# Reordering the setup and p's low part in a graph-attention kernel on one core

## The chip, the core and the metric

The kernel runs on one core of a Trainium2 chip. Its five engines run side by side and wait for each other through semaphores: TensorE (PE in the rows) multiplies matrices, VectorE (DVE) and ScalarE (ACT) work element by element on SBUF and PSUM, GpSimd (POOL) works on SBUF only, and SyncE (SP) issues most of the transfers. PEld is TensorE's load of weights. The metric is device time in microseconds (us), the median of several runs. A profiled execution gives the rows below; its clock starts with the first instruction of the span.

## The reference

128 graphs of 128 nodes and 512 features. Cut to what matters:

```
output = einsum('bni,io->bno', x, weight)
q = einsum('bni,io->bno', x, wq);  k = einsum('bni,io->bno', x, wk)
alpha = einsum('bno,bmo->bnm', q, k)
alpha = maximum(alpha, 0) * (adj != 0)
alpha = softmax(alpha, axis=1)
x = layernorm(x + einsum('bnm,bmo->bno', alpha, output))      # over 512 features, eps 1e-5
```

All of it is float32.

## The kernel before

Graphs are taken two at a time, as 64 pairs. alpha is computed as x M x^T with M = wq wk^T, which the setup forms once. Every float32 operand of a matmul is split in a high part (a cast to the type that TensorE multiplies, on ACT) and a low part (whole less high, on DVE or POOL); a product is then three matmuls: high by high, high by low, low by high. Products of 512 by 512 matrices are cut in 2 by 2 blocks and done with seven block products instead of eight. Their names are those of the blocks: A11, A12, A22, S1, S2, S3, S4; the S are sums of blocks, which somebody has to form first (for x on POOL, for M and W in the setup).

For each pair there is a y (x times M, transposed; `y_...` names, tile `yt`), a v (x times W beside y, which gives x W and alpha in one go; `v_...` names, tile `vt`), the softmax (`masked`, `neg_max`, `expd`, `row_inv`, then `p_hi` and `p_lo`), the attention product `attend` (p times v, L494), the residual sum and the layer norm. Line 279 is the matmul of all y and v products, line 862 is DVE's subtraction `low` for all low parts, line 1184 is POOL's, line 865 DVE's addition `add`.

A loop body treats four pairs, one in each `half(r, k)`. In half k TensorE interleaves v of pair k and y of pair k + 2, and puts `attend` of pair k - 1 in the middle of it. The other engines have their own `half(r, k)`, an order written out by hand. On DVE, half k begins with the row maximum of pair k - 1, sums for y and v, `divide` (`row_inv`), `v_rest_low` (v's low part, 128x768), then `x_lo_part` of pair k + 4 (the low part of one block of x, 128x256), then `p_low` of pair k - 1 (two instructions, L987), then sums of v (`v_u3_c22`) and y. ACT's `p_high` (L655) is what `p_low` needs. In even halves POOL runs `keep` (the adjacency mask) and one `x_lo_part` at that time.

The setup has its own order. SP brings the transposed wq and wk, the first pairs' x (`raw`), and W (`w_raw`, one transfer), and later adj. TensorE runs 16 matmuls on zeros, then the 48 matmuls of M (L503) into four banks, each of which counts up `m_done`. ACT casts the parts of W (`w_hi_pair`), copies M's blocks out (`mt`, `m_hi_pair`); DVE forms the low parts and sums. Pairs 0 and 1 use eight products instead of seven: `first_step` does their y (256 rows at once, 128x512 matmuls), `first_half(0)` and `first_half(1)` their v, interleaved with y of pairs 2 and 3. `first_y`, `first_v_c22`, `first_v_c11` and `first_v_c12_c21` take the results out, on ACT (high) and DVE (low); they count up `first_y_hi`, `first_y_lo`, `first_v_hi` and `first_v_lo`. POOL forms the sums of x for pairs 2 and 3, then the four sums of W (`wt`, L1281 to L1289), then x's for pair 4, and W's low parts (`wr_lo`, `wy_lo`). The later tiles lie over the setup's: `adj_in` over the end of `wt`.

Of the kernel before, what the change touches and what calls it, by code (L numbers as in the profile page):

```python
# [13 lines left out]
P = 128  # L14
# [21 lines left out]
def graph_attention_layernorm(nc, xt, x, adjt, w, wqt, wkt, out):  # L36
# [10 lines left out]
    with ctx:  # L47
# [42 lines left out]
        x_in += [sb(f"x_in{s}", [P, 2, d]) for s in range(2, 4)]  # L90
        adj_in = [sb(f"adj_in{s}", [P, 2, nodes], I32) for s in range(2)]
# [4 lines left out]
        p_hi, p_lo = sb("p_hi", [P, 2, nodes], F32R), sb("p_lo", [P, 2, nodes], F32R)  # L96
# [41 lines left out]
        w_loaded = sem("w_loaded")  # L138
# [61 lines left out]
        def _(sp):  # L200
# [50 lines left out]
            half(-1, 2)  # L251
# [21 lines left out]
        def _(pe):  # L273
# [59 lines left out]
            def first_half(k):  # L333
# [40 lines left out]
                y(S3, y_b, 0)  # L374
                whole_v(A22, A22, slot, v_c[:, with_alpha], True)
# [16 lines left out]
            def half(r, k):  # L392
# [107 lines left out]
            def m_products(o, i):  # L500
                c = slice(i * P, (i + 1) * P)
                for n, (a, b) in enumerate([(wq_hi, wk_hi), (wq_hi, wk_lo), (wq_lo, wk_hi)]):
                    last = nc.tensor.matmul(m_bank[i], a[:, o, c], b[:, o, :], start=o == n == 0,  # L503
                                            stop=o == chunks - 1 and n == 2)
                return last


            for o in range(2):
                pe.wait_ge(wqk_split, 2 * (o + 1))
                for i in range(chunks):  # L510
                    m_products(o, i)
            for i in range(chunks):
                for o in range(2, chunks):
                    if i == 0:
                        pe.wait_ge(wqk_split, 2 * (o + 1))
                    last = m_products(o, i)
                last.then_inc(m_done, 1)
# [16 lines left out]
        def _(act):  # L534
# [250 lines left out]
            m_hi_sum(S1, 1)  # L785

            x_hi_a11(0, 2)
            x_hi_a11(0, 3)
            m_hi_sum(S2, 2)
# [9 lines left out]
            first_y(1, 0, c11_c21)  # L799
            x_hi_a2(0, 3)  # L800
            first_y(1, 1, c12_c22)
# [3 lines left out]
            act.wait_ge(wt_done, 4)  # L805
            nc.scalar.copy(wr_hi[:, 0:2, :, :], wt[:, 2:4, :, :]).then_inc(wt_hi_done, 1)
# [3 lines left out]
            y_c11(0, 2)  # L810
            nc.scalar.copy(wr_hi[:, S4 - S2, :, :], block_of(w_raw, 2, 2)).then_inc(w_hi_done, 1)
            first_v_c11(0)
# [6 lines left out]
            w_t_hi(S1)  # L819
            x_hi_a11(0, 5)  # L820
            p_high(0, 0)
# [38 lines left out]
        def _(dve):  # L860
# [147 lines left out]
            def half(r, k):  # L1008
# [91 lines left out]

            c11_c21, c12_c22 = slice(A11, S1 + 1, S1 - A11), slice(A12, A22 + 1)
# [8 lines left out]
            w_lo_pair(slice(A11, S1 + 1, S1 - A11), 1)  # L1110
            w_lo_pair(slice(A12, A22 + 1), 2)
# [34 lines left out]
            dve.wait_ge(w_hi_done, 3)  # L1146
            low(wr_lo[:, S4 - S2, :, :], block_of(w_raw, 2, 2), wr_hi[:, S4 - S2, :, :]).then_inc(w_split, 1)
# [14 lines left out]
            first_v_c11(1)  # L1162
            first_v_c12_c21(1)
# [18 lines left out]
        def _(pool):  # L1182
# [114 lines left out]
            cols = slice(P, P + HALF)  # L1297
            for k, nth in ((S1, 2), (A22, 3)):

                if k == A22:  # L1300
                    half(0, 1)
                pool.wait_ge(wt_hi_done, nth)
                low(wy_lo[:, k, :, cols], wt[:, k - A22, :, :], wy_hi[:, k, :, cols]).then_inc(wt_split, 1)
            for k in range(2, 4):
# [53 lines left out]
```

## Time and profile before

| what | us |
|---|---|
| median of 3 runs | 866.44 (866.34 to 866.47) |
| the profiled execution's own time | 866.36 |
| its span, first to last instruction | 864.6 |
| TensorE's matmuls busy | 842.7 (97%) |
| DVE busy | 726.8 (84%) |
| ACT busy | 629.4 (73%) |
| POOL busy | 619.7 (72%) |

Matmuls overlap: one begins before the one ahead of it has ended, so a busy share of 97% doesn't mean that each runs at its peak rate. A time in the text like 299.87 is a point of the span.

### The profile page before, as it was taken

The page shows a single profiled execution, that of the slowest core. Times are in us where ns is not written, and L with a number is a line of the kernel's source. Part 1 is how long each engine was busy: PE and PEld are TensorE (multiplying, and loading weights), DVE is VectorE, ACT ScalarE, POOL GpSimd, SP SyncE. Part 2 cuts the span into 40 slices and gives each one's busy share as a digit, 9 for nine tenths or more (in the row PEclk, how much of TensorE's full clock was granted, in tenths as well). Part 3 has the DMA queues.
Part 4 walks back from the last instruction along what each step waited for, and adds up shares of the span by engine and source line. Part 5 has one row for each costly group of instructions (what it writes and reads, how often), then busy time and mean ns, then how long its engine had stood idle before and what let it go on. Part 6 is the DMA issues. An engine that isn't in the chain of part 4 may idle for free.

```text
span 864.6 us, 19898 instructions
## 1 busy us (share of the span) xinstructions
PE 842.7 (97%) x5800; PEld 808.5 (94%) x5800; DVE 726.8 (84%) x1802; ACT 629.4 (73%) x1647; POOL 619.7 (72%) x699
## 2 busy tenths in 40 slices
PE   8999999999999999999999999999999999999994
PEld 5889999999999999999999999999999999999994
DVE  6978888888888888888888888888888888888874
ACT  6557867777767777777777777777777777877766
POOL 1888777778777778777777777777777777777441
PEclk9999999999999999999999999999999999999997
DMA  7124343444343344343344343334343344344223
GB/s 274 53 82 161 115 150 113 128 134 158 109 151 115 128 127 158 109 154 117 123 127 158 111 156 125 112 127 158 117 150 125 111 130 155 128 140 129 85 81 123
DMA packets 54585, 112.52 MB, mean 130 GB/s; under 512 B 4256, under 2 KB 12448, under 8 KB 54432
## 3 DMA queue, kind: packets, MB, share of 16 engines
q1 hardware_dynamic: 54272, 111.69, 39.7%
q10 hardware_dynamic: 288, 0.52, 0.2%
q8 instruction: 12, 0.20, 0.1%
q14 instruction: 13, 0.11, 0.0%
HBM read 78.64 MB, written 33.55 MB: 130 GB/s over the span
## 4 chain that ended last, share of the span: by engine, by line
PE 78%; DVE 7%; issue 5%; ACT 5%; POOL 3%; DMA 2%; SPq 0%; ACTq 0%; DVEq 0%; POOLq 0%
PE banks L279 67%; PE banks L494 11%; DVE v_lo L862 3%; ACT expd L645 3%; DVE p_lo L987 2%; DMA wkt_raw<-in_wkt 1%; DMA wqt_raw<-in_xt 1%; POOL wr_lo L1184 0%; DVE row_inv L981 0%; ACT xo_hi L547 0%; ACT squares L666 0%; DMA adj_in<-in_adjt 0%; POOL wt L1289 0%; DVE xo_lo L862 0%; SPq L235 0%
## 5 line engine op out<-in xcount | busy, mean ns | idle before, releaser
L279 PE MATMUL banks<-xo_hi,m_hi 128*128 128x256 f32 (+1 forms) x884 | 250.1, 283 | 1.2 <-DVE m_lo L862 1.2
L279 PE MATMUL banks<-xo_hi,m_lo 128*128 128x256 f32 (+1 forms) x884 | 250.1, 283 | 0.0
L279 PE MATMUL banks<-xo_lo,m_hi 128*128 128x256 f32 (+1 forms) x884 | 250.0, 283 | 0.0
L279 PE MATMUL banks<-wy_hi,xo_hi 128*128 128x384 f32 (+1 forms) x528 | 177.8, 337 | 3.2 <-DVE wy_lo L862 1.6
L1184 POOL TENSOR_TENSOR wy_lo<-yt,wy_hi 128x384 fp32r<-128x384 f32 (+2 forms) x93 | 95.3, 1024 | 115.1 <-ACT wy_hi L612 73.6
L279 PE MATMUL banks<-wy_hi,xo_lo 128*128 128x384 f32 (+1 forms) x528 | 177.5, 336 | 0.0
L279 PE MATMUL banks<-wy_lo,xo_hi 128*128 128x384 f32 (+1 forms) x528 | 176.8, 335 | 0.0
L279 PEld LDWEIGHTS banks<-xo_hi,m_hi 128*128 128x128 f32 x884 | 166.6, 188 | 4.3 <-issue 1.6
L1184 POOL TENSOR_TENSOR xo_lo<-raw,xo_hi 128x768 fp32r<-128x768 f32 x120 | 168.3, 1402 | 0.0
L279 PEld LDWEIGHTS banks<-xo_hi,m_lo 128*128 128x128 f32 x884 | 166.3, 188 | 0.6
L279 PEld LDWEIGHTS banks<-xo_lo,m_hi 128*128 128x128 f32 x884 | 166.2, 188 | 0.7
L865 DVE TENSOR_TENSOR vt<-banks,vt 128x256 f32<-128x256 f32 x310 | 129.7, 419 | 33.8 <-PE banks L279 30.5
L865 DVE TENSOR_TENSOR yt<-banks,yt 128x256 f32<-128x256 f32 x310 | 129.6, 418 | 24.3 <-ACT yt L580 15.0
L1243 POOL TENSOR_TENSOR rstd<-var_eps,minus_half 128x2 f32<-128x2 f32 x63 | 45.3, 719 | 90.8 <-DVE var_eps L1005 90.8
L674 ACT ACTIVATE x_in<-x_in,offset,rstd 128x512 f32<-128x512 f32 x126 | 96.0, 810 | 18.8 <-POOL offset L1245 18.8
L279 PEld LDWEIGHTS banks<-wy_hi,xo_hi 128*128 128x128 f32 x528 | 99.2, 188 | 6.7 <-issue 3.8
L279 PE MATMUL banks<-wr_lo,xo_hi 128*128 128x256 f32 x372 | 104.6, 281 | 0.0
L279 PE MATMUL banks<-wr_hi,xo_lo 128*128 128x256 f32 x372 | 104.5, 281 | 0.0
L279 PE MATMUL banks<-wr_hi,xo_hi 128*128 128x256 f32 x372 | 104.2, 280 | 0.0
L279 PEld LDWEIGHTS banks<-wy_lo,xo_hi 128*128 128x128 f32 x528 | 99.1, 188 | 2.7
L279 PEld LDWEIGHTS banks<-wy_hi,xo_lo 128*128 128x128 f32 x528 | 99.1, 188 | 0.0
L862 DVE TENSOR_TENSOR xo_lo<-raw,xo_hi 128x256 fp32r<-128x256 f32 (+1 forms) x126 | 92.1, 733 | 1.6 <-ACT xo_hi L547 1.2
(121 smaller groups left out, 1911.4 us busy)
## 6 DMA issues: line engine op xcount, KB each, us to landing
x_in<-in_x SPq DMA_DIRECT2D x64, 512.0 KB, 4.1
out_y<-x_in SPq DMA_DIRECT2D x63, 512.0 KB, 3.0
raw<-in_xt SPq DMA_DIRECT2D x62, 512.0 KB, 3.4
adj_in<-in_adjt SPq DMA_DIRECT2D x64, 128.0 KB, 2.1
wqt_raw<-in_wqt SPq DMA_DIRECT2D x4, 256.0 KB, 5.2
w_raw<-in_w SPq DMA_DIRECT2D x1, 1024.0 KB, 10.4
wkt_raw<-in_wkt ACTq DMA_DIRECT2D x2, 256.0 KB, 4.4
wkt_raw<-in_wkt SPq DMA_DIRECT2D x2, 256.0 KB, 6.8
```

The costliest lines, as they stand in the source:

```text
L279: last = nc.tensor.matmul(to, lt[:, c, :], rt[:, c, :], start=opens and c == n == 0, stop=c == 1 and n == 2, skip_group_check=not opens)
L494: last = nc.tensor.matmul(attended[b], p[:, b, :], v[:, cols], start=n == 0, stop=n == 2)
L645: last = nc.scalar.activation(expd[:, b, :], masked[:, b, :], ACT.Exp, bias=neg_max[:, b:b + 1], accum_out=row_sum[:, b:b + 1])
L674: last = nc.scalar.activation(x_in[s][:, b, :], x_in[s][:, b, :], ACT.Identity, bias=offset[t][:, b:b + 1], scale=rstd[t][:, b:b + 1])
L862: return nc.vector.tensor_tensor(lo, whole, hi.bitcast(F32), ALU.subtract)
L865: return nc.vector.tensor_tensor(to, one, other, ALU.add)
L987: last = nc.vector.scalar_tensor_tensor(out=p_lo[:, b, :], in0=expd[:, b, :], scalar=row_inv[:, b:b + 1], in1=p_hi[:, b, :].bitcast(F32), ...
L1184: return nc.gpsimd.tensor_tensor(lo, whole, hi.bitcast(F32), ALU.subtract)
L1243: nc.gpsimd.tensor_tensor(rstd[t][:, :], var_eps[t][:, :], minus_half[:, :], ALU.pow).then_inc(rstd_done, 1)
```

## The change

- SP: W comes in two transfers of half its size, one ahead of and one behind the x of pairs 2 and 3; adj's first transfer is issued right behind them, no longer behind `wt_split`.
- SBUF: `p_hi` and `p_lo` lie ahead of `adj_in`, so that they, and not `adj_in`, cover the end of `wt`.
- TensorE: M's high products of a chunk come first and wait for the casts alone; the products with low parts follow. Three waits are moved: the first v asks for one of W's two low parts and asks for the second later; half(0, 2) starts with one of the first pairs' last low parts still open and asks for it ahead of its second v product.
- ACT: M's copies and casts stand ahead of W's casts, which are pulled apart; further pieces of the setup change places.
- DVE: W's low parts stand behind M's and are pulled apart; three low parts of W's sums (`w_t_lo`) move here from POOL; further pieces change places. In every half `p_low` stands ahead of the first `x_lo_part`.
- POOL: x's sums for pair 4 and the first `keep` stand ahead of W's sums, which wait for the end of the first y (`first_y_done`); W's low parts are gone; x's low parts of pair 4 wait for DVE's of pairs 2 and 3.

The diff, cut to its core:

```diff
@@ sync
-            sp.dma_start(w_raw[:, :, :], w).then_inc(w_loaded, 16)
+            load_w(0)
             sp.wait_ge(wqk_split, 2 * chunks)
             for k in range(2, 4):
                 sp.wait_ge(raw_loaded[k % 2], 16)
                 load_raw(0, k)
+            load_w(1)
+            half(-1, 2)
...
-            sp.wait_ge(wt_split, 1)
-            half(-1, 2)
@@ tensor
                 y(A11, y_a, 1, opens=True)
                 if k == 0:
-                    pe.wait_ge(w_split, 2)
+                    pe.wait_ge(w_split, 1)
                     pe.wait_ge(first_y_lo, 3)
...
                 y(S3, y_b, 0)
+                if k == 0:
+                    pe.wait_ge(w_split, 2)
                 whole_v(A22, A22, slot, v_c[:, with_alpha], True)
...
-                        pe.wait_ge(first_v_lo, 3 * FIRST)
+                        pe.wait_ge(first_v_lo, 3 * FIRST - 1)
...
+                        pe.wait_ge(first_v_lo, 3 * FIRST)
                         pe.wait_ge(wt_split, 1)
                     v_product(S2, slot, s, v_b, opens=True)
...
             for o in range(2):
+                pe.wait_ge(wqk_hi_done, 2 * (o + 1))
+                for i in range(chunks):
+                    m_product(wq_hi, wk_hi, o, i, first=o == 0)
                 pe.wait_ge(wqk_split, 2 * (o + 1))
                 for i in range(chunks):
-                    m_products(o, i)
+                    m_product(wq_lo, wk_hi, o, i)
+                    m_product(wq_hi, wk_lo, o, i)
@@ scalar
-            act.wait_ge(w_loaded, 16)
-            w_hi_pair(slice(A11, S1 + 1, S1 - A11), 1)
-            w_hi_pair(slice(A12, A22 + 1), 2)
             act.wait_ge(m_done, 2)
             nc.scalar.copy(mt[:, S3 - A22, :, :], m_block(1, 2)).then_inc(m_copied, 1)
             m_hi_pair(slice(A11, S3 + 1, S3 - A11), 1)
             m_hi_pair(slice(A12, S4 + 1, S4 - A12), 2)
-            m_hi_sum(S1, 1)
+            act.wait_ge(w_loaded[0], 16)
+            w_hi_pair(slice(A11, S1 + 1, S1 - A11), 1)
...
             x_hi_s123(0, 3)
+            act.wait_ge(w_loaded[1], 16)
+            w_hi_pair(slice(A12, A22 + 1), 2)
             m_hi_sum(A22, 3)
@@ vector, half(r, k)
                     v_rest_low(r, k - 1)
+                if there(r, k - 1):
+                    p_low(r, k - 1)
                 if there(r, k + 4):
                     x_lo_part(r, k + 4, A11, A12, 1, x_lo_a)
-                if there(r, k - 1):
-                    p_low(r, k - 1)
@@ vector, setup
             def first_v_c22(q):
...
+                dve.wait_ge(x_lo_s[q], 2)
+                dve.wait_ge(x_lo_a[q], 2)
...
+            def w_t_lo(lo, t0, t1, hi, nth):
+                dve.wait_ge(wt_hi_done, nth)
+                whole = wt[:, t0, :, :] if t1 == t0 + 1 else wt[:, t0:t1, :, :]
+                low(lo, whole, hi).then_inc(wt_split, 1)
...
-            w_lo_pair(slice(A11, S1 + 1, S1 - A11), 1)
-            w_lo_pair(slice(A12, A22 + 1), 2)
             m_lo_of(A11, m_block(1, 1), 1)
...
             m_sum(m_t2, m_block(2, 2), mt[:, m_t1, :, :])
-            m_lo_of(S1, mt[:, m_t1, :, :], 3)
+            w_lo_pair(slice(A11, S1 + 1, S1 - A11), 1)
...
+            first_y(0, 0, c11_c21)
             m_lo_of(S2, mt[:, m_t2, :, :], 4)
...
             first_y(1, 0, c11_c21)
+            m_lo_of(S1, mt[:, m_t1, :, :], 3)
+            first_y(1, 1, c12_c22)
             m_lo_of(S3, mt[:, m_t3, :, :], 6)
-            first_y(1, 1, c12_c22)
+            y_u2_add(0, 2)
+            w_lo_pair(slice(A12, A22 + 1), 2)
             x_lo_part(0, 2, A12, S1, 3, x_lo_a)
             x_lo_part(0, 3, A12, S1, 3, x_lo_a)
-            y_u2_add(0, 2)
             m_lo_of(A22, mt[:, m_t4, :, :], 5)
+            y_u3_c22(0, 2)
             x_lo_part(0, 2, S4, S4 + 1, 4, x_lo_s)
             x_lo_part(0, 3, S4, S4 + 1, 4, x_lo_s)
-            y_u3_c22(0, 2)
...
             first_v_c11(0)
-            dve.wait_ge(w_hi_done, 3)
-            low(wr_lo[:, S4 - S2, :, :], block_of(w_raw, 2, 2), wr_hi[:, S4 - S2, :, :]).then_inc(w_split, 1)
+            w_t_lo(wr_lo[:, 0:2, :, :], 2, 4, wr_hi[:, 0:2, :, :], 1)
             first_v_c12_c21(0)
@@ gpsimd, setup
-            pool.wait_ge(w_loaded, 16)
+            s1_s3(0, 4)
+            s2_s4(0, 4)
+            edges_here(0, 0)
+            keep(0, 0)
+            pool.wait_ge(half_set, 1)
+            pool.wait_ge(first_y_done, WHOLE)
+            for h in range(2):
+                pool.wait_ge(w_loaded[h], 16)
             nc.gpsimd.tensor_tensor(wt[:, 1, :, :], block_of(w_raw, 1, 2), block_of(w_raw, 1, 1), ALU.subtract
                                     ).then_inc(wt_done, 1)
...
-            s1_s3(0, 4)
-            s2_s4(0, 4)
-            pool.wait_ge(half_set, 1)
-            pool.wait_ge(wt_hi_done, 1)
-            low(wr_lo[:, 0:2, :, :], wt[:, 2:4, :, :], wr_hi[:, 0:2, :, :]).then_inc(wt_split, 1)
-            half(0, 0)
...
+            s1_s3(0, 5)
+            s2_s4(0, 5)
+            for pp in range(2):
+                pool.wait_ge(x_lo_s[pp], 2)
+            x_lo_part(0, 4, S1, S4, 2)
+            x_lo_part(0, 4, S4, S4 + 1, 4)
+            for k in range(1, 4):
                 half(0, k)
```

## Rows read from the trace of the kernel before

**Rows 1.** The page: busy time of each engine, share of the span, instructions.

```profile
PE 842.7 (97%) x5800; PEld 808.5 (94%) x5800; DVE 726.8 (84%) x1802; ACT 629.4 (73%) x1647; POOL 619.7 (72%) x699
```

**Rows 2.** TensorE's waits, whole run: line and releaser: us in total, times, longest.

```profile
PE banks L494 <- DVE p_lo L987: 9.0, 28, 4.2
```

**Rows 3.** Timeline of an even half: start, us, engine, line, operation, [idle before, releaser].

```profile
297.87 0.94 DVE L862 TENSOR_TENSOR v_lo<-vt,v_hi 128x768 fp32r<-128x768 f32 x1
298.72 0.97 DVE L862 TENSOR_TENSOR xo_lo<-raw,xo_hi 128x256 fp32r<-128x256 f32 x1
299.61 0.60 DVE L987 SCALAR_TENSOR_TENSOR p_lo<-expd,row_inv,p_hi 128x128 fp32r<-128x128 f32 x2
300.14 0.87 DVE L865 TENSOR_TENSOR vt<-banks,vt 128x256 f32<-128x256 f32 x2
...
298.07 0.69 ACT L655 ACTIVATE p_hi<-expd,row_inv 128x128 fp32r<-128x128 f32 x2 [0.17 <-DVE row_inv L981]
...
298.23 1.18 POOL L1184 TENSOR_TENSOR xo_lo<-raw,xo_hi 128x256 fp32r<-128x256 f32 x1
302.19 1.86 POOL L1184 TENSOR_TENSOR xo_lo<-raw,xo_hi 128x768 fp32r<-128x768 f32 x1
...
299.75 0.28 PE L279 MATMUL banks<-xo_lo,m_hi 128*128 128x256 f32 x1
299.87 0.28 PE L279 MATMUL banks<-xo_hi,m_lo 128*128 128x256 f32 x1
300.35 0.49 PE L494 MATMUL banks<-v_hi,p_hi 128*128 128x512 f32 x1 [0.19 <-DVE p_lo L987]
300.68 0.39 PE L494 MATMUL banks<-v_lo,p_hi 128*128 128x512 f32 x1
300.91 0.39 PE L494 MATMUL banks<-v_hi,p_lo 128*128 128x512 f32 x1
```

**Rows 4.** Timeline of the odd half behind it, DVE and TensorE.

```profile
310.33 0.61 DVE L987 SCALAR_TENSOR_TENSOR p_lo<-expd,row_inv,p_hi 128x128 fp32r<-128x128 f32 x2
...
313.12 0.40 PE L494 MATMUL banks<-v_hi,p_hi 128*128 128x512 f32 x1
```

**Rows 5.** Timeline of the even half of pair 60, which loads no x.

```profile
813.62 0.94 DVE L862 TENSOR_TENSOR v_lo<-vt,v_hi 128x768 fp32r<-128x768 f32 x1
814.47 1.09 DVE L987 SCALAR_TENSOR_TENSOR p_lo<-expd,row_inv,p_hi 128x128 fp32r<-128x128 f32 x2
...
814.38 0.78 POOL L1184 TENSOR_TENSOR xo_lo<-raw,xo_hi 128x256 fp32r<-128x256 f32 x1
```

**Rows 6.** Timeline of TensorE in the setup, around its three stops.

```profile
17.67 0.39 PE L503 MATMUL banks<-wk_lo,wq_hi 128*128 128x512 f32 x1
17.90 0.39 PE L503 MATMUL banks<-wk_hi,wq_lo 128*128 128x512 f32 x1
19.52 0.47 PE L279 MATMUL banks<-xo_hi,m_hi 128*128 128x512 f32 x1 [1.24 <-DVE m_lo L862]
...
32.95 0.41 PE L279 MATMUL banks<-wy_hi,xo_hi 128*128 128x384 f32 x1 [1.58 <-DVE wy_lo L862]
...
59.64 0.41 PE L279 MATMUL banks<-wy_hi,xo_hi 128*128 128x384 f32 x1 [1.45 <-issue]
```

**Rows 7.** Timeline of DVE and POOL in the setup, two neighbours.

```profile
34.53 1.22 DVE L862 TENSOR_TENSOR xo_lo<-wkt_raw,xo_hi 128x512 fp32r<-128x512 f32 x1
...
33.98 1.23 POOL L1196 TENSOR_TENSOR raw<-raw 128x256 f32<-128x256 f32 x1
```

**Rows 8.** Timeline of ACT in the setup: W's casts and M's.

```profile
15.26 2.00 ACT L734 CAST wy_hi<-w_raw 128x1024 fp32r<-128x1024 f32 x2 [0.72 <-DMA w_raw<-in_w]
...
17.63 1.93 ACT L740 CAST m_hi<-banks 128x1024 fp32r<-128x1024 f32 x2
```

**Rows 9.** Groups by form, whole run: count, busy us, mean ns, idle before.

```profile
L1184 POOL TENSOR_TENSOR wy_lo<-yt,wy_hi 128x512 fp32r<-128x512 f32 x31 | 40.1, 1295 | 9.7 <-ACT wy_hi L603 7.7
L862 DVE TENSOR_TENSOR wy_lo<-w_raw,wy_hi 128x1024 fp32r<-128x1024 f32 x2 | 2.4, 1224 | 1.0 <-ACT wy_hi L734 1.0
```

More of the change, by code:

```diff
@@ L90, in graph_attention_layernorm @@
         x_in += [sb(f"x_in{s}", [P, 2, d]) for s in range(2, 4)]
+        p_hi, p_lo = sb("p_hi", [P, 2, nodes], F32R), sb("p_lo", [P, 2, nodes], F32R)
         adj_in = [sb(f"adj_in{s}", [P, 2, nodes], I32) for s in range(2)]
@@ L95, in graph_attention_layernorm @@
         expd = sb("expd", [P, 2, nodes])
-        p_hi, p_lo = sb("p_hi", [P, 2, nodes], F32R), sb("p_lo", [P, 2, nodes], F32R)
         banks = ctx.enter_context(nc.psum_tensor("banks", [P, 8, BANK], F32))
@@ L137, in graph_attention_layernorm @@
         wqk_loaded = [sem(f"wqk_loaded{o}") for o in range(chunks)]
-        w_loaded = sem("w_loaded")
+        w_loaded = [sem(f"w_loaded{h}") for h in range(2)]
         raw_loaded = [sem(f"raw_loaded{s}") for s in range(2)]
@@ L237, in _, with load_w @@
                     sp.dma_start(wkt_raw[:, o, :], wkt[:, o, :]).then_inc(wqk_loaded[o], 16)
+            def load_w(h):
+                sp.dma_start(w_raw[:, 2 * h:2 * h + 2, :], w[:, 2 * h:2 * h + 2, :]).then_inc(w_loaded[h], 16)
             for k in range(2):
                 load_raw(0, k)
-            sp.dma_start(w_raw[:, :, :], w).then_inc(w_loaded, 16)
+            load_w(0)
             sp.wait_ge(wqk_split, 2 * chunks)
@@ L499, in _, with m_product @@
                 nc.tensor.matmul(bank[2], zeros[:, 0:P], zeros[:, :], start=True, stop=True)
[L500 to L505, printed above, removed]
+            def m_product(a, b, o, i, first=False, last=False):
+                return nc.tensor.matmul(m_bank[i], a[:, o, i * P:(i + 1) * P], b[:, o, :], start=first, stop=last)
             for o in range(2):
+                pe.wait_ge(wqk_hi_done, 2 * (o + 1))
+                for i in range(chunks):
+                    m_product(wq_hi, wk_hi, o, i, first=o == 0)
                 pe.wait_ge(wqk_split, 2 * (o + 1))
                 for i in range(chunks):
-                    m_products(o, i)
+                    m_product(wq_lo, wk_hi, o, i)
+                    m_product(wq_hi, wk_lo, o, i)
             for i in range(chunks):
@@ L514, in _ @@
                     if i == 0:
+                        pe.wait_ge(wqk_hi_done, 2 * (o + 1))
+                    m_product(wq_hi, wk_hi, o, i)
+                for o in range(2, chunks):
+                    if i == 0:
                         pe.wait_ge(wqk_split, 2 * (o + 1))
-                    last = m_products(o, i)
+                    m_product(wq_lo, wk_hi, o, i)
+                    last = m_product(wq_hi, wk_lo, o, i, last=o == chunks - 1)
                 last.then_inc(m_done, 1)
@@ L784, in _ @@
             m_hi_pair(slice(A12, S4 + 1, S4 - A12), 2)
-            m_hi_sum(S1, 1)
+            act.wait_ge(w_loaded[0], 16)
+            w_hi_pair(slice(A11, S1 + 1, S1 - A11), 1)
             x_hi_a11(0, 2)
             x_hi_a11(0, 3)
+            m_hi_sum(S1, 1)
             m_hi_sum(S2, 2)
@@ L799, in _ @@
             first_y(1, 0, c11_c21)
+            x_hi_a2(0, 2)
+            first_y(1, 1, c12_c22)
             x_hi_a2(0, 3)
-            first_y(1, 1, c12_c22)
             y_s1_copy(0, 2)
@@ L810, in _ @@
             y_c11(0, 2)
+            act.wait_ge(wt_done, 4)
+            nc.scalar.copy(wr_hi[:, 0:2, :, :], wt[:, 2:4, :, :]).then_inc(wt_hi_done, 1)
+            first_v_c11(0)
             nc.scalar.copy(wr_hi[:, S4 - S2, :, :], block_of(w_raw, 2, 2)).then_inc(w_hi_done, 1)
-            first_v_c11(0)
             first_v_c12_c21(0)
@@ L819, in _ @@
             w_t_hi(S1)
+            p_high(0, 0)
             x_hi_a11(0, 5)
-            p_high(0, 0)
             y_hi_first_slot(0, 2)
@@ L1099, in first_v_c12_c21 @@
                 low(v_lo[q][:, HALF:3 * HALF], v_b, v_hi[q][:, HALF:3 * HALF]).then_inc(first_v_lo, 1)
+            w_cols = slice(P, P + HALF)
+            def w_t_lo(lo, t0, t1, hi, nth):
+                dve.wait_ge(wt_hi_done, nth)
+                whole = wt[:, t0, :, :] if t1 == t0 + 1 else wt[:, t0:t1, :, :]
+                low(lo, whole, hi).then_inc(wt_split, 1)
             c11_c21, c12_c22 = slice(A11, S1 + 1, S1 - A11), slice(A12, A22 + 1)
@@ L1123, in _ @@
             m_sum(m_t3, m_block(2, 2), mt[:, m_t3, :, :])
+            first_y(0, 0, c11_c21)
             m_lo_of(S2, mt[:, m_t2, :, :], 4)
-            first_y(0, 0, c11_c21)
+            first_y(0, 1, c12_c22)
             x_lo_part(0, 2, A11, A12, 1, x_lo_a)
             x_lo_part(0, 3, A11, A12, 1, x_lo_a)
-            first_y(0, 1, c12_c22)
             x_lo_part(0, 2, S1, S4, 2, x_lo_s)
@@ L1131, in _ @@
             first_y(1, 0, c11_c21)
+            m_lo_of(S1, mt[:, m_t1, :, :], 3)
+            first_y(1, 1, c12_c22)
             m_lo_of(S3, mt[:, m_t3, :, :], 6)
-            first_y(1, 1, c12_c22)
+            y_u2_add(0, 2)
+            w_lo_pair(slice(A12, A22 + 1), 2)
             x_lo_part(0, 2, A12, S1, 3, x_lo_a)
             x_lo_part(0, 3, A12, S1, 3, x_lo_a)
-            y_u2_add(0, 2)
             m_lo_of(A22, mt[:, m_t4, :, :], 5)
+            y_u3_c22(0, 2)
             x_lo_part(0, 2, S4, S4 + 1, 4, x_lo_s)
             x_lo_part(0, 3, S4, S4 + 1, 4, x_lo_s)
-            y_u3_c22(0, 2)
             first_v_c22(0)
@@ L1150, in _ @@
             y_c12_add(0, 2)
-            x_lo_part(0, 4, A12, S1, 3, x_lo_a)
+            dve.wait_ge(w_hi_done, 3)
+            low(wr_lo[:, S4 - S2, :, :], block_of(w_raw, 2, 2), wr_hi[:, S4 - S2, :, :]).then_inc(w_split, 1)
             y_u2_add(0, 3)
             divide(0, 0)
+            x_lo_part(0, 4, A12, S1, 3, x_lo_a)
+            p_low(0, 0)
+            w_t_lo(wy_lo[:, S1, :, w_cols], 1, 2, wy_hi[:, S1, :, w_cols], 2)
             x_lo_part(0, 5, A11, A12, 1, x_lo_a)
-            p_low(0, 0)
             y_u3_c22(0, 3)
@@ L1162, in _ @@
             first_v_c11(1)
+            w_t_lo(wy_lo[:, A22, :, w_cols], 0, 1, wy_hi[:, A22, :, w_cols], 3)
             first_v_c12_c21(1)
@@ L1290, in _ @@
                                     ).then_inc(wt_done, 1)
-            s1_s3(0, 4)
-            s2_s4(0, 4)
-            pool.wait_ge(half_set, 1)
-            pool.wait_ge(wt_hi_done, 1)
-            low(wr_lo[:, 0:2, :, :], wt[:, 2:4, :, :], wr_hi[:, 0:2, :, :]).then_inc(wt_split, 1)
-            half(0, 0)
[L1297 to L1304, printed above, removed]
+            s1_s3(0, 5)
[5 more added lines that the diff above has]
+            for k in range(1, 4):
                 half(0, k)
```

3 lines of the change are left out of this document (removed).

## Prediction

> **What bounds the kernel now.** I read the page first: TensorE's matmuls are busy for 97% of the span [rows 1], so time can only be won where TensorE stands still, and each such place has to be found. Next came the waits of TensorE. Apart from the start, four kinds are left: one on M's low part, one on yT's low part, one without a named releaser (these three are in the setup), and one on p's low part that returns with every second pair [rows 2, 6]. Last came the timelines around each of them.
>
> The recurring one is worth most. 28 waits for p_lo add up to 9.0 us, of which one, the last pair's, is 4.2 [rows 2]; the 27 others come to 0.18 each, and all but one of them stand in the long middle of the run, in every second pair. The wait as printed is too small, because matmuls overlap. In [rows 3] the last matmul before p starts at 299.87 and its kind follows one another every 0.12, so p's could start at 299.99; it starts at 300.35: 0.36 lost, and about 0.34 over the others. Its successor comes 0.33 later, where attend matmuls else follow every 0.23: another 0.10, since the weights are only loaded after the wait. So a pass of two pairs loses about 0.44. Why p is late: on DVE v's low part ends at 298.81, then x's low part of four pairs ahead takes 0.97, then p_lo runs and ends at 300.21, and TensorE starts 0.13 later [rows 3]. The x_lo is four pairs early; nothing needs it then.
>
> **The change, part by part.**
>
> *p's low part ahead of x's.* Its input p_hi is done at 298.76 [rows 3], before v_lo ends, so in the even halves DVE doesn't wait for it. But p_lo now meets what x_lo met. A clean 128x256 subtraction would be far shorter than 0.97; POOL's own xo_lo runs 298.23 to 299.41, and x_lo ends 0.28 behind it [rows 3]. In the setup the same: a DVE x_lo begun at 34.53 lasts till 35.75, 0.54 behind a POOL subtraction that ended at 35.21 [rows 7]. So DVE and POOL operations on SBUF take turns. How long p_lo takes in that place is shown by the one even half whose x_lo is missing because no pair is left to load [rows 5]: v_lo ends at 814.56, POOL's xo_lo at 815.16, and p_lo, two instructions, takes 1.09 and ends at 815.56: 1.00 behind v_lo. In the loop it ends 1.40 behind v_lo (298.81 to 300.21). Saved: 0.40 of the 0.44. The rest is the weight load, which would need p about 0.05 earlier still. 26 of the printed waits stand behind an x_lo, and by the code the two even halves after them, pairs 55 and 57, do so too, if with less of a wait: I count 28, and 28 x 0.40 = 11.2, taken as 11.1. Bounds: 0.21 a pass if p_lo is held to POOL's end and then needs its whole 0.60 [rows 3] (5.9 in all), and 0.44 (12.3).
>
> The Trainium skill (SBUF — State Buffer, section "SBUF: two separate sides") says that the pair of ports which DVE shares with GpSimd is an exclusive lock, held for the whole instruction, and that a DVE operation with two SBUF inputs is fully blocked meanwhile. Taken to the letter that gives the lower bound, 0.21; the row of 814.47 shows p_lo only 0.40 behind POOL's end, part of its time overlapped, and I go by the row.
>
> In the odd halves nothing is won or lost: p_lo ends at 310.94 and TensorE starts on it at 313.12 [rows 4]. What goes behind p_lo is late by at most 0.6: x_lo, whose reader is a half away, and v's next sum, which in the even half now starts when it does today (300.14), since the same instructions stand ahead of it in another order. TensorE would ask for it after six attend matmuls of 0.23, at 301.4; its first part ends at about 300.6 [rows 3].
>
> *M's copies ahead of W's on ACT and DVE.* Today ACT casts W from 15.26 to 17.26 and only then copies M [rows 8]. M's matmuls follow one another every 0.228 and the last starts at 17.90 [rows 6], so the first two of its four blocks, six matmuls each, are done two blocks earlier, at about 15.6. With W's cast behind, m_hi starts at 16.1 instead of 17.63; TensorE starts the first yT 1.89 after m_hi's start (19.52 less 17.63), which gives 18.0, ahead of TensorE's own 18.13. Removed: 19.52 - 18.13 = 1.39. Putting M's high products first leaves its 48 matmuls and their end as they are, since they already run without a gap: 0.
>
> *W's sums wait for the first yT.* Today's stop before 32.95 (1.58 printed, 1.74 with the overlap) is for yT's low part, which stood behind x_lo's held up by POOL's sums of W [rows 6, 7]. With POOL quiet, it is there at about 29.5 where TensorE asks at 29.7. Removed: 1.74.
>
> *The relaxed wait on the last first-pair low part.* 1.45 printed before 59.64, 1.61 with the overlap [rows 6]. TensorE first does two products (six of 0.175 and six of 0.117, 1.75) before it needs that part. Removed: 1.61. The three make 4.74.
>
> *What it gives back.* W's four sums now start with the end of the first yT, at about 29.2, and W's low parts (one of 1024 columns, two of 512) move from POOL to DVE. On POOL a 512 operation takes 1.30, on DVE 1.22 for 1024 and about 0.68 for 512 clean, an estimate from the 1024's row [rows 9]; and they take turns. From 29.2 on, the queue alternates four sums, a POOL sum of x, and on DVE two m_lo, W's second low part and two x_lo: 4 x 1.25 and 0.6 on POOL, 4 x 0.55 and 1.1 on DVE, 8.9 in all, which ends at about 38.1 (an estimate). TensorE, the earlier gaps gone, asks for that second x_lo at 36.7. New stall: 1.45. Two smaller ones, by the same walk: 0.3 for M's S1 part, now behind S2's, and 0.24 where the first v's bank comes free behind W's 1024-column part. Together 2.0, and the setup's net is 2.7. Bounds: 4.7 if nothing collides, 1.0 if two more POOL operations get in between (1.3 each, less the 0.9 that TensorE has in hand by then).
>
> *At nothing:* W's transfer in two halves and adj's first transfer earlier. They are hidden behind M's matmuls and the first yT; if the second x pair were late by more than 5 us it would show at the first yT's successor. DVE's two added waits are on its own finished work.
>
> Sum, against this execution's own 866.36 (span 864.6 and 1.76 around it; the median of the runs shown is 0.08 higher): 866.36 - 11.1 - 2.7 = 852.56, said as 852.5.
>
> **The rivals.** 0.2% (1.7 us) is about what a measurement of this kernel can tell from no change.
>
> *p_lo held in full.* Gain 0.21 a pass: 866.4 - 5.9 - 2.7 = 857.8. For it: x_lo and p_lo both read SBUF twice. Against it: [rows 5]. 0.15. By that rule of the skill to the letter this would be the result.
>
> *Setup gains eaten.* DVE takes over 2.6 us of POOL's work just where it has little room; net 0, loop as forecast: 855.3. 0.07.
>
> *The stall moves.* Another wait of the even half, hidden by 0.36 today, ends last, and the loop stays at its pace: 863.7. TensorE shows no other wait in the loop [rows 2], but a hidden slack under 0.4 isn't printed. 0.08.
>
> *Slower.* x_lo, now behind p_lo, is overtaken by POOL's 1.86 operation [rows 3], and v's sum behind it is late by that. It has 0.7 in hand (300.6 and 0.13 against 301.4); over 1.1 late it eats p's gain, and at 1.86 TensorE loses 1.1 in place of 0.44: 28 x 0.7 = 20 less the setup's 2.7, 883. Against it: POOL's operation waits for a result that stands behind v's sum on DVE. 0.04.
>
> **How the numbers follow.** The forecast has 0.66, with its own range of 849 to 854.5 (setup 1.0 to 4.7, loop 10.4 to 12.3). Adding "setup gains eaten" (0.07) and the better half of "held in full" (0.08) gives 0.81 for 849 to 857.5. Faster: 0.66 + 0.15 + 0.07 + 0.05 of the moved stall = 0.93; same 0.03; slower 0.04.
>
> **What would show it.** In the loop: p_lo directly behind v_lo, about 1.1 long in even halves, TensorE's wait on it gone or below 0.05, and a pass of two pairs 0.4 shorter. In the setup: the first yT at about 18.1, no stop behind the first y of pair 2, and a new one of about 1.5 on an x_lo near 36.7. I'd be wrong if p_lo took turns twice, or if DVE fell behind in the setup by more than 2 us.

## The result and the profile after

The changed kernel takes 851.07 us (median of 4 runs, 850.94 to 851.64) against 866.46 for the kernel before in the same comparison (866.34 to 866.7): a ratio of 0.9822, 95% interval 0.981 to 0.9833. The forecast was 852.5. Its profiled span is 849.4.

I read three things in the trace of after: whether TensorE's waits for p are gone, how DVE and POOL take turns in the halves, and which stops are left in the setup. First the page's busy times and TensorE's waits over the whole run (us in total, times, longest):

```profile
PE 834.7 (98%) x5800; PEld 808.0 (95%) x5800; DVE 718.6 (85%) x1805; ACT 631.1 (74%) x1647; POOL 639.4 (75%) x696
```

```profile
PE banks L501 <- DVE p_lo L1000: 4.4, 2, 4.2
...
PE banks L283 <- DVE xo_lo L875: 0.8, 1, 0.8
PE banks L283 <- DVE v_lo L875: 0.7, 1, 0.7
PE banks L283 <- DVE yt L878: 0.3, 1, 0.3
```

Of the 28 waits for p [rows 2] the last pair's 4.2 and one of about 0.2 are left. The other three lines are stops in the setup, at other places than before [rows 6].

The gain can be split by the start of TensorE's attend products. The next two fences are the third attend and the last one, of before and of after:

```profile
80.59 0.39 PE L494 MATMUL banks<-v_hi,p_hi 128*128 128x512 f32 x1
...
854.75 0.80 PE L494 MATMUL banks<-v_hi,p_hi 128*128 128x512 f32 x1 [4.16 <-DVE p_lo L987]
```

```profile
77.87 0.39 PE L501 MATMUL banks<-v_hi,p_hi 128*128 128x512 f32 x1
...
839.53 0.79 PE L501 MATMUL banks<-v_hi,p_hi 128*128 128x512 f32 x1 [4.21 <-DVE p_lo L1000]
```

By the third attend after is 2.72 ahead, by the last one 15.22. So in these two profiles the setup gave 2.7 and the loop 12.5, where 2.7 and 11.1 were forecast. How much of the 2.7 belongs to the one execution is taken up below.

**The even half of after**, the timeline that answers to [rows 3]:

```profile
290.94 0.94 DVE L875 TENSOR_TENSOR v_lo<-vt,v_hi 128x768 fp32r<-128x768 f32 x1
...
291.31 1.17 POOL L1211 TENSOR_TENSOR xo_lo<-raw,xo_hi 128x256 fp32r<-128x256 f32 x1
291.87 1.02 DVE L1000 SCALAR_TENSOR_TENSOR p_lo<-expd,row_inv,p_hi 128x128 fp32r<-128x128 f32 x2
292.81 0.41 DVE L875 TENSOR_TENSOR xo_lo<-raw,xo_hi 128x256 fp32r<-128x256 f32 x1
293.14 0.87 DVE L878 TENSOR_TENSOR vt<-banks,vt 128x256 f32<-128x256 f32 x2
...
293.74 0.40 PE L501 MATMUL banks<-v_hi,p_hi 128*128 128x512 f32 x1
293.97 0.40 PE L501 MATMUL banks<-v_lo,p_hi 128*128 128x512 f32 x1
```

p_lo stands directly behind v_lo, meets POOL's subtraction and ends at 292.89, 1.01 behind v_lo's end (291.88). [rows 5] had led to 1.00. x_lo behind it now takes 0.41 where it took 0.97. TensorE takes p up at 293.74, 0.85 after it was done; in [rows 3], where it waited, it started 0.14 after, so some 0.7 is now in hand. The second matmul follows in 0.23: the weights were loaded in time. A pass of two pairs takes 25.38, 0.45 less than before.

By the new order alone p should have come 0.04 late, not 0.7 early. What else has changed on the way to it is in the odd half ahead, where the engines now take turns in another order. First before, then after, in such a half:

```profile
291.15 1.29 POOL L1184 TENSOR_TENSOR wy_lo<-yt,wy_hi 128x512 fp32r<-128x512 f32 x1 [0.16 <-ACT wy_hi L603]
...
291.51 1.21 DVE L906 TENSOR_TENSOR yt<-yt 128x256 f32<-128x256 f32 x1
```

```profile
284.34 0.29 DVE L958 SCALAR_TENSOR_TENSOR masked<-masked,kept 128x128 f32<-128x128 f32 x1
...
285.00 0.51 DVE L919 TENSOR_TENSOR yt<-yt 128x256 f32<-128x256 f32 x1
...
285.19 1.48 POOL L1211 TENSOR_TENSOR wy_lo<-yt,wy_hi 128x512 fp32r<-128x512 f32 x1
```

Before, POOL began first, and DVE's difference of y, 0.36 behind it, was held till POOL ended. After, DVE begins first by 0.19 and POOL is the one that is held. The mean of that DVE operation over its 31 instances fell from 1174 to 575 ns, while two of its neighbours about even out (DVE's low part of y 1242 to 986, its 512-column x_lo 798 to 1029): some 0.6 less on DVE ahead of p.

One pass of after ran with POOL's low part first, as before, and shows p without that help:

```profile
133.09 1.06 DVE L919 TENSOR_TENSOR yt<-yt 128x256 f32<-128x256 f32 x1
...
140.19 1.02 DVE L1000 SCALAR_TENSOR_TENSOR p_lo<-expd,row_inv,p_hi 128x128 fp32r<-128x128 f32 x2
...
141.39 0.44 PE L501 MATMUL banks<-v_hi,p_hi 128*128 128x512 f32 x1
141.67 0.40 PE L501 MATMUL banks<-v_lo,p_hi 128*128 128x512 f32 x1
```

The difference of y is held here (1.06), and p_lo is done at 141.21, only 0.18 before TensorE takes it up. TensorE doesn't stop for it, but the second matmul follows in 0.28 instead of 0.23: 0.05 is lost to the weights, about the 0.04 of the forecast. A small stop of 0.07 in the products ahead (at 137.62) comes with it.

**The setup of after**, TensorE's timeline, answering to [rows 6]:

```profile
17.32 0.39 PE L508 MATMUL banks<-wk_lo,wq_hi 128*128 128x512 f32 x1
17.55 0.39 PE L283 MATMUL banks<-xo_hi,m_hi 128*128 128x512 f32 x1
...
29.03 0.28 PE L283 MATMUL banks<-xo_hi,m_lo 128*128 128x256 f32 x1
29.45 0.41 PE L283 MATMUL banks<-wy_hi,xo_hi 128*128 128x384 f32 x1
...
36.27 0.34 PE L283 MATMUL banks<-wy_hi,xo_lo 128*128 128x384 f32 x1
37.42 0.39 PE L283 MATMUL banks<-xo_hi,m_hi 128*128 128x256 f32 x1 [0.82 <-DVE xo_lo L875]
...
44.53 0.28 PE L283 MATMUL banks<-xo_hi,m_lo 128*128 128x256 f32 x1
45.47 0.38 PE L283 MATMUL banks<-wy_hi,xo_hi 128*128 128x256 f32 x1 [0.66 <-DVE v_lo L875]
...
60.53 0.34 PE L283 MATMUL banks<-wy_hi,xo_lo 128*128 128x384 f32 x1
61.13 0.39 PE L283 MATMUL banks<-xo_hi,m_hi 128*128 128x256 f32 x1 [0.27 <-DVE yt L878]
```

The first yT follows M's last matmul in 0.23: no stop. The stop of [rows 6] at 59.64 is gone too, and the one at 32.95 is down to 0.30, at 29.45. The others, each less one matmul's normal spacing: 0.98 at 37.42, 0.82 at 45.47, 0.43 at 61.13, one of 0.16 at 30.73, and 0.1 each for the weights behind all five: 3.2 in all, where 2.0 were forecast.

### The profile page after: what moved, and what is told of

The parts are those of the page before. It is cut to its first block, busy times and chain, and to the rows that moved or that the text cites. A ratio compares the mean times of both kernels' runs of the same rounds, so it can differ in the third digit from the quotient of the medians.

```text
span 849.4 us, 19904 instructions
## 1 busy us (share of the span) xinstructions
PE 834.7 (98%) x5800; PEld 808.0 (95%) x5800; DVE 718.6 (85%) x1805; ACT 631.1 (74%) x1647; POOL 639.4 (75%) x696
## 4 chain that ended last, share of the span: by engine, by line
PE 93%; DVE 4%; ACT 1%; issue 1%; POOL 0%; POOLq 0%; DVEq 0%; ACTq 0%
PE banks L283 81%; PE banks L501 10%; PE banks L508 1%; DVE xo_lo L875 1%; DVE wy_lo L875 1%; PE banks L506 1%; DVE m_lo L875 1%; DVE yt L878 0%; ACT squares L678 0%; DVE v_lo L875 0%; DVE mt L1075 0%; ACT expd L657 0%; ACT p_hi L667 0%; DVE x_in L1011 0%; DVE wr_lo L875 0%
## 5 line engine op out<-in xcount | busy, mean ns | idle before, releaser
L1211 POOL TENSOR_TENSOR wy_lo<-yt,wy_hi 128x384 fp32r<-128x384 f32 (+2 forms) x93 | 101.3, 1089 | 70.4 <-ACT wy_hi L607 37.8
L875 DVE TENSOR_TENSOR xo_lo<-raw,xo_hi 128x256 fp32r<-128x256 f32 (+1 forms) x126 | 115.3, 917 | 0.4 <-ACT xo_hi L741 0.4
```

Of the source, the lines that this page charges most:

```text
L875: return nc.vector.tensor_tensor(lo, whole, hi.bitcast(F32), ALU.subtract)
L1211: return nc.gpsimd.tensor_tensor(lo, whole, hi.bitcast(F32), ALU.subtract)
```

## Experiments

**p's order alone.** On the kernel before:

```diff
@@ vector, half(r, k)
-                if there(r, k + 4):
-                    x_lo_part(r, k + 4, A11, A12, 1, x_lo_a)
                 if there(r, k - 1):
                     p_low(r, k - 1)
+                if there(r, k + 4):
+                    x_lo_part(r, k + 4, A11, A12, 1, x_lo_a)
```

> The kernel before with one edit: p_low ahead of the first x_lo_part in every half of DVE. Theory (the loop's gain is p's order alone, 0.44 a pass of two pairs, 28 passes): 854.1 us, 12.4 under the kernel before, TensorE's waits on p_lo gone but for the last two pairs, the setup's three stops as before. Rival (the wait only went because the setup shifted the engines against each other): 861 or more, with the printed waits on p_lo still there. Rival (p_lo is held to POOL's end in full): 860.5.

Measured: 853.89 (853.75 to 853.98), ratio 0.9855 (0.9839 to 0.9872), 12.4 under before. The waits for p are gone as in after. The setup comes out where it did before (the third attend starts at 80.63, before at 80.59), though in this execution its stops are shared out otherwise: 0.56, 0.52 and 1.45 are printed at the three places of [rows 6], and 0.89 ahead of the first v (at 47.07), where the profile of before has next to nothing (at 47.03). From the third attend to the last it takes 761.52, against 774.16 before and 761.66 in after. So the loop's whole gain is this one exchange, the new order of turns included: the mean of DVE's difference of y is 561 ns here.

```profile
L906 DVE TENSOR_TENSOR yt<-yt 128x256 f32<-128x256 f32 x31 | 17.4, 561 | 1.1
```

**The setup alone.** The same exchange undone in after:

```diff
@@ vector, half(r, k)
-                if there(r, k - 1):
-                    p_low(r, k - 1)
                 if there(r, k + 4):
                     x_lo_part(r, k + 4, A11, A12, 1, x_lo_a)
+                if there(r, k - 1):
+                    p_low(r, k - 1)
```

> The changed kernel with p_low put back behind x_lo_part. Theory: only the setup's share is left, 2.7 to 3.1 us under the kernel before, 863.4 to 863.8, with 26 or so waits on p_lo of 0.18 as before. Rival (setup and loop aren't additive, since a better phase in the setup shortens the loop's wait too): below 860.

Measured: 863.93 (863.49 to 864.29), ratio 0.9971 (0.996 to 0.9983), 2.3 under before; the waits for p are back at 8.7 in 27, and the difference of y takes 1178 ns again. 12.4 and 2.3 are 14.7; both together took 15.4 off. The rest of 0.7 is about as much as the runs of one kernel differ.

**Another way to p.** On the kernel before, with p_low left where it was, POOL's short x_lo_part goes ahead of `keep`, so that DVE's x_lo doesn't meet it:

```diff
@@ gpsimd, half(r, k)
-                if there(r, k):
-                    keep(r, k)
                 if j == 0 and there(r, k - 1) and there(r, k + 3):
                     x_lo_part(r, k + 3, S4, S4 + 1, 4)
+                if there(r, k):
+                    keep(r, k)
```

> The kernel before, DVE's order untouched; on POOL, in even halves, x_lo_part of the pair three ahead stands before keep and no longer behind it, so that POOL has done with it before DVE comes to its own x_lo. Theory (DVE's x_lo of 0.97 waits for POOL's turn on SBUF; its own work is 0.41): x_lo falls to about 0.41, p_lo ends 0.4 to 0.5 earlier, TensorE's wait on it goes and the time is 854 to 856. If keep, which reads SBUF once, holds DVE in the same way, x_lo stays near 0.7 and the time falls half as much. Rival (x_lo is slow there for its own sake and only DVE's order can help): 866.4, x_lo still 0.97.

Measured: 859.97 (859.14 to 860.28), ratio 0.9922 (0.9906 to 0.9939): 6.3 off, half of what p's order gave. The even half of this run:

```profile
295.96 0.74 POOL L1184 TENSOR_TENSOR xo_lo<-raw,xo_hi 128x256 fp32r<-128x256 f32 x1
296.68 1.86 POOL L1235 TENSOR_SCALAR kept<-adj_in 128x256 f32<-128x256 int32 x1
...
297.51 0.61 DVE L862 TENSOR_TENSOR xo_lo<-raw,xo_hi 128x256 fp32r<-128x256 f32 x1
298.05 0.60 DVE L987 SCALAR_TENSOR_TENSOR p_lo<-expd,row_inv,p_hi 128x128 fp32r<-128x128 f32 x2
...
298.79 0.49 PE L494 MATMUL banks<-v_hi,p_hi 128*128 128x512 f32 x1
299.12 0.40 PE L494 MATMUL banks<-v_lo,p_hi 128*128 128x512 f32 x1
```

Away from POOL's subtraction x_lo falls from 0.97 to 0.61, so it was the neighbour that made it long. It doesn't fall to the 0.41 of after, and `keep` beside it is itself held: its mean is 1633 ns, before 1096. p is done at 298.65 and the printed waits of the loop are gone but for the two at the end, yet the second attend matmul still follows in 0.33, not 0.23: the weights of p come just too late, 0.1 a pass and 2.5 in all. The rest of what is missing lies in 13 of the passes, where TensorE makes small stops in its y and v products, 0.25 to 0.35 a pass and 3.9 in all. They are those in which DVE's mask (`masked`, in the odd half) begins 0.01 to 0.03 behind POOL's second sum of x and takes 0.85 to 0.88; in the others it begins 0.3 behind, as in before, and only the weights are lost. The two sums make up the 6.4 by which this loop is longer than that of after (768.01 against 761.66). The difference of y takes 1117 ns: the odd half doesn't run in the order of after.

**The same edit on after** asks whether that is the price of the new order on POOL or only p's lateness.

```diff
@@ gpsimd, half(r, k)
-                if there(r, k):
-                    keep(r, k)
                 if j == 0 and there(r, k - 1) and there(r, k + 3):
                     x_lo_part(r, k + 3, S4, S4 + 1, 4)
+                if there(r, k):
+                    keep(r, k)
```

> The kernel after, with POOL's x_lo_part ahead of keep in every even half, the edit that gave 6.3 of 12.4 on the kernel before. It asks where the other half went. If the order of POOL's two operations costs something of its own in the odd halves (weights that come just in time, 0.1 each): slower than after by 3 to 6, 854 to 857, with spacings of 0.2 between the first two matmuls of y's products as there. If in that run p was still just late in even halves, and nothing else: p now has 0.85 in hand and the order doesn't matter, 851.1, within 0.4.

Measured: 853.07 (852.51 to 854.74), ratio 0.9846 (0.9833 to 0.986): 2.0 slower than after, less than the one expectation and more than the other. Five attend products come 0.3 to 0.5 later than after's pace has them, most of the others keep it within 0.02. The five are the passes in which DVE's mask begins 0.02 to 0.04 behind POOL's second sum of x. One of them:

```profile
412.25 0.74 POOL L1218 TENSOR_TENSOR raw<-raw 128x256 f32<-128x256 f32 x1
412.95 1.34 POOL L1211 TENSOR_TENSOR wy_lo<-yt,wy_hi 128x512 fp32r<-128x512 f32 x1
...
412.28 0.86 DVE L958 SCALAR_TENSOR_TENSOR masked<-masked,kept 128x128 f32<-128x128 f32 x1
...
413.51 1.06 DVE L919 TENSOR_TENSOR yt<-yt 128x256 f32<-128x256 f32 x1
```

DVE's mask comes 0.03 behind POOL's sum of x, takes 0.86, and with that the difference of y starts behind POOL's low part. In after the mask starts at 284.34, 0.08 ahead of POOL's sum, and takes 0.29. A tenth of a microsecond decides in which order the half runs. In 17 other halves of this run the mask begins 0.18 to 0.34 behind and the difference of y takes 1.1 to 1.2 as well (the mean of all is 1015 ns), and TensorE keeps its pace: p is ahead of TensorE by 0.5 there. So the 2.0 come with the mask's close start, and not with the long difference of y alone. POOL's order thus has a price of its own, small as long as p has slack.

**The setup, edit by edit, on after.** The wait on the last first-pair low part back:

```diff
@@ tensor, half(r, k)
-                        pe.wait_ge(first_v_lo, 3 * FIRST - 1)
+                        pe.wait_ge(first_v_lo, 3 * FIRST)
```

> The changed kernel with the old wait at the start of half(0, 2): all six low parts of the first pairs. Theory (1.61 came from that wait alone): TensorE stops 1.4 to 1.6 before that half, of which the stop at 61.1 (0.54) may be saved, so 852.1 to 852.7. Rival (another wait stands right behind it): 851.1.

Measured: 852.44 (852.0 to 852.55), 1.4 over after; the stop is back at 58.45 with the 1.45 of [rows 6], and the one at 61.13 (0.43) is gone in exchange:

```profile
58.45 0.41 PE L283 MATMUL banks<-wy_hi,xo_hi 128*128 128x384 f32 x1 [1.45 <-issue]
```

POOL's wait on the first yT taken away:

```diff
@@ gpsimd, setup
-            pool.wait_ge(first_y_done, WHOLE)
```

> The changed kernel without POOL's wait for the first yT ahead of W's sums: they follow x's sums and keep at once, at about 27.7 and not 28.75. Theory (POOL and DVE take turns, so all that stands between the sums and x's low part moves up by the same): the stop at 37.4 shrinks from 1.1 to 0.1, the first yT's low part comes later by less than 0.5: 850.2 to 851.0. Rival (the wait for yT is what took the old stop away): the stop before the first v grows by over 1 us, 851.8 or more.

Measured: 851.01 (850.43 to 851.51), the same as after. W's sums start only 0.8 earlier (27.99 instead of 28.75), since x's sums for pair 4 stand ahead of them in POOL's queue anyway; a stop for yT's low part is back (0.90 printed, at 30.86), and the two later ones shrink (by the spacing 0.43 at 38.09 and 0.26 at 45.56, where after has 0.98 and 0.82). So the wait takes most of that stop away (0.30 is left at 29.45 in after) and gives it back behind. What the rest of the new order took off the old 1.58 can't be read from one profile: with before's own setup that stop was 0.52 in the run with p's order alone.

ACT's first cast of W back ahead of M's copies:

```diff
@@ scalar, setup
+            act.wait_ge(w_loaded[0], 16)
+            w_hi_pair(slice(A11, S1 + 1, S1 - A11), 1)
             act.wait_ge(m_done, 2)
...
-            act.wait_ge(w_loaded[0], 16)
-            w_hi_pair(slice(A11, S1 + 1, S1 - A11), 1)
```

> The kernel after, with ACT's first cast of W (128x1024, 1.05 us in the profile of after) put back ahead of the copies of M; the second cast, which before stood there too, stays behind. The theory (the copies of M set the start of the first yT): the copy of M's S3 part starts at about 16.1 instead of 15.03, the high part of M's first two blocks with it, and TensorE's first yT, 1.89 after that high part's start, comes at about 18.5 instead of 17.55: a stop of 0.9 behind M, and 852.0 (851.7 to 852.2). The rival (the first yT is set by M's own end, and M's copies had room): no stop, 851.1.

Measured: 851.45 (851.28 to 851.64), 0.4 over after, which is not told from no change: the ratio to the kernel before is 0.9825 (0.9812 to 0.9839), against 0.9822 for after, and before's own median moved between 866.26 and 866.63 from one comparison to the next. The trace speaks for the rival.

```profile
14.48 1.05 ACT L746 CAST wy_hi<-w_raw 128x1024 fp32r<-128x1024 f32 x1
15.75 0.59 ACT L793 COPY mt<-banks 128x512 f32<-128x512 f32 x1 [0.22 <-PE banks L508]
...
18.05 0.39 PE L508 MATMUL banks<-wk_lo,wq_hi 128*128 128x512 f32 x1
18.27 0.40 PE L283 MATMUL banks<-xo_hi,m_hi 128*128 128x512 f32 x1
```

The cast is over 0.22 before M's first blocks are, so it holds nothing up: the first yT follows M in 0.22, and nothing stops behind M. I had missed that W's first half lands early enough for the cast. What cost 1.39 before was then, by [rows 8], the second cast and the wait for W's one big transfer (0.72); no run put these back alone.

M's old order of products:

```diff
@@ tensor, setup
-                    m_product(wq_lo, wk_hi, o, i)
-                    m_product(wq_hi, wk_lo, o, i)
+                    m_products(o, i)
```

> The changed kernel with M's products in the old order, the three products of a block together and each chunk's start waiting for the low parts. Theory as predicted (the order is worth nothing, M starts when the warm-up ends): 851.1. Rival (TensorE really waited for the first low part; the high products let it start 0.58 earlier, 6.43 and not 7.01, and all behind it moves along): 851.6 to 851.7, M's first matmul near 7.0.

Measured: 851.48 (851.2 to 851.72), 0.4 over after, with ranges that overlap (the ratio is 0.9827, 0.9813 to 0.984). The profiled execution of it has a stop ahead of M:

```profile
1.34 5.17 PE L506 MATMUL banks<-zeros 128*128 128x512 bf16 x16 [1.34 <-POOL zeros L1297]
6.66 0.50 PE L510 MATMUL banks<-wk_hi,wq_hi 128*128 128x512 f32 x1
...
5.92 0.68 DVE L870 TENSOR_TENSOR wk_lo<-wkt_raw,wk_hi 128x512 fp32r<-128x512 f32 x1
```

In the old order a chunk's first product waits for both low parts, and wk's is there at 6.60. In this execution the matmuls on zeros took 5.17, so TensorE was ready sooner, and from the length of the zeros to the first yT it is 0.4 behind the new order (17.68 less 5.17 is 12.51; 17.55 less 5.44 is 12.11 in after). The run with POOL's order on the kernel before, which has the old order too, shows the same: zeros of 4.91, and M's first matmul at 6.69. In the profile of before the zeros took 6.02, and nothing waited. Little of it reaches the loop: the third attend comes at 78.01, 0.14 behind after's.

**Two steps further.** The stop at 45.47 waits for the first v's low part, which stands behind W's 1024-column part on DVE. That part goes behind it:

```diff
@@ vector, setup
-            w_t_lo(wr_lo[:, 0:2, :, :], 2, 4, wr_hi[:, 0:2, :, :], 1)
             first_v_c12_c21(0)
+            w_t_lo(wr_lo[:, 0:2, :, :], 2, 4, wr_hi[:, 0:2, :, :], 1)
             row_max(0, 0)
```

> The changed kernel with one exchange on DVE in the setup: the low part of the first pair's last v block (first_v_c12_c21) ahead of W's 1024-column low part. Theory (that subtraction, 1.21, is what TensorE waits for at 45.47, 0.92 in all): the stop goes, 850.2. Rival (DVE is behind anyway, so the next stop grows by as much): 851.1.

Measured: 850.40 (849.99 to 850.77), ratio 0.9812 (0.9799 to 0.9826), 0.7 under after; that stop is gone from the waits, and the third attend comes at 77.37, 0.50 ahead of after's, although M starts 0.53 later. On top of it, POOL's third and fourth sums of W wait for the second x's low part:

```diff
@@ gpsimd, setup
             pool.wait_ge(wt_done, 1)
+            pool.wait_ge(x_lo_a[1], 2)
             nc.gpsimd.tensor_tensor(wt[:, 2, :, :], block_of(w_raw, 2, 2), wt[:, 1, :, :], ALU.subtract
```

> The version with v's low part ahead of W's 1024-column part (850.40), and POOL's third and fourth sum of W wait for the second x's low part. The theory (the stop of 1.07 near 37.4 is DVE's turn-taking with those two sums): x's low part, three DVE operations of 1.8 behind two POOL sums, comes at least 1.0 earlier, the stop is gone, and W's sums still come in time for the first v: 849.4. The rival (the same work only collides later: sums and W's 1024-column part end 3.5 later and a stop of 0.5 to 2 appears between 44 and 56): 850.0 to 851.5.

Measured: 848.94 (848.61 to 849.4), ratio 0.9796 (0.9782 to 0.9809): 2.1 under after and the fastest of all. DVE's rows at the stop of 37.42, first in after, then here:

```profile
32.54 1.98 DVE L875 TENSOR_TENSOR wy_lo<-w_raw,wy_hi 128x1024 fp32r<-128x1024 f32 x1
34.45 1.78 DVE L875 TENSOR_TENSOR xo_lo<-wqt_raw,xo_hi 128x512 fp32r<-128x512 f32 x1
36.15 1.22 DVE L875 TENSOR_TENSOR xo_lo<-wkt_raw,xo_hi 128x512 fp32r<-128x512 f32 x1
```

```profile
33.02 1.21 DVE L875 TENSOR_TENSOR wy_lo<-w_raw,wy_hi 128x1024 fp32r<-128x1024 f32 x1
34.15 0.68 DVE L875 TENSOR_TENSOR xo_lo<-wqt_raw,xo_hi 128x512 fp32r<-128x512 f32 x1
34.75 0.68 DVE L875 TENSOR_TENSOR xo_lo<-wkt_raw,xo_hi 128x512 fp32r<-128x512 f32 x1
```

The same three subtractions take 4.83 (32.54 to 37.37) beside POOL's sums and 2.41 (33.02 to 35.43) with POOL waiting. The stop at 37.42 is gone, one of 0.52 at 31.21 stands in the place of two small ones, and the sums are still in time for the first v.

## Why the prediction was right, step by step

*p's low part.* The mechanism held: 26 of the 28 printed waits are gone, so are the smaller losses of pairs 55 and 57 that made up the 28 passes, and p_lo ends 1.01 behind v_lo, against 1.00 from [rows 5]. The term was sized at 0.40 a pass, 11.1 in all; it measured 0.45 and 12.5, just over the upper bound of 12.3. What failed is the residue: I let 0.04 a pass stand for the weight load, on the assumption that what leads up to v_lo stays as it was. That assumption failed: the order of turns in the odd half flipped, and p came 0.6 earlier. That the flip comes with p's order is shown by two pairs of runs (561 and 575 ns with it, 1174 and 1178 without); why p's order brings it about is not shown. What it is worth can be estimated from the one pass of after that ran without it (133.09 to 141.67): 0.05 lost at p, as the residue had it, or 1.4 over 28 passes, which is the 1.4 by which the loop gave more than 11.1.

*Held in full* is excluded by the row of 291.87: POOL's subtraction ended at 292.48, and p_lo, two instructions that take 0.60 clear of POOL, ended 0.41 behind it. The Trainium skill (SBUF — State Buffer, section "SBUF: two separate sides") has a DVE instruction with two SBUF inputs blocked for the whole of a GpSimd instruction that reads SBUF. The subtractions of 1.78 that take 0.68 without POOL agree with it in kind; the 0.41 shows that part of a held operation passes meanwhile, as far as POOL's end is right in the profile, which calls POOL's spans rough.

*The three setup stops.* Two are gone, and little is left of the third. M's copies: the first yT right behind M, as forecast; that it starts at 17.55 and not 18.1 is M's own earlier start. The relaxed wait: 1.61 forecast, 1.4 timed when it is put back, since the stop at 61.13 goes with it. W's sums: 1.74 forecast, and 0.4 of it is left (0.30 at 29.45 and its weights). Of what the wait itself takes, nothing reaches the end, by the run without it.

*What it gives back.* The stop on the second x_lo was forecast as 1.45 near 36.7 and is 1.08 at 37.4 with its weight load, by the walk of the two queues; POOL's sums ran to 35.68 there. M's S1 part was forecast as 0.3 and is 0.24 (at 30.73). Mis-sized was the first v behind W's 1024-column part: 0.24 forecast, 0.92 measured, of which 0.37 stood there before (at 47.03, too short to be printed), and 0.7 won when the two change places. The 0.54 at 61.13 was not foreseen: it was hidden behind the stop that the change removed. Together, with what is left at 29.45, 3.2 instead of 2.0. By the same spacing the stops of before come to 5.3 in this stretch, so the stops alone gave 2.2; M's start, 0.58 earlier in this profile than in that of before, makes it 2.7. That the net agrees with the forecast to a tenth is luck to that extent: the run of the setup alone, with M 1.11 later than in after, has its third attend at 78.54, 2.05 ahead of before. By the times of the runs the setup is worth 2.3 (alone, on before) to 2.8 (after less p's order alone).

*M's high products first: 0.* Right for the execution that was profiled, where the zeros took 6.02. Where they are shorter the old order waits for wk's low part, 0.4 in the run above; that the median moves by it is not clear from the runs.

*The other rivals.* The stall did not move within the loop: nothing but p was printed there before, and nothing is now. The setup's gains were not eaten: 2.3 to 2.8 are left by the times of the runs. For "slower" x_lo would have had to be long again behind p_lo: it takes 0.41, and v's next sum starts at 293.14, where TensorE, six matmuls of 0.23 behind 293.74, asks for it at about 295.1.

## What to carry to other kernels

In an order written by hand, look ahead of each operation that TensorE waits for, and ask what stands there that nobody needs yet: one exchange of two operations was worth 12.4 of the 15.4 us. Where two engines take turns, an operation's price is its neighbour's too, so ask first what the other engine runs at that moment; moving two sums by nearly 4 us halved the time of three of DVE's subtractions. A stop removed uncovers the next within the same stretch, so a net is worked out by walking all queues on. A printed wait is not its price: in the setup the relaxed wait was worth 1.4 where its stop was 1.61, and in the loop a printed 0.18 was worth 0.45, with the overlap and the weights.

## What was not expected of the hardware

- POOL's mask, an operation with one input, takes 1.10 on the mean and 1.63 to 1.65 when it stands beside DVE's subtractions, and DVE's x_lo there takes 0.61 where it takes 0.41 alone.
- Which engine gets the first turn can hang on 0.1 us and then holds through most of a run: 575 ns or 1174 ns for the same operation, as a mean over 31. What TensorE loses by it can't be read from that mean: in one run the passes whose mask began 0.02 to 0.04 behind POOL's sum lost 0.3 to 0.5, and those with one 0.2 to 0.3 behind lost nothing.
- The 16 matmuls on zeros at the start took between 4.91 and 6.54 in the profiles of these kernels, which are alike there. M's start shifts with them, but only part of that reaches the loop: with the setup of after M starts at 6.43, 6.98 and 7.54 in three profiles, and the third attend at 77.87, 78.06 and 78.54. A setup gain under 1 us can't be read from one profile against another, and the length of the zeros can't simply be taken off.
